# Four transformer batches and their experts: two stages, or batch b's layers beside batch b-1's experts

## The edit

There is one static order of events for the whole program, `ORDER`, and every engine goes through it and issues its part of each event. Batch 0's layers stand alone, with the splitting of all expert weights (`prep`) among them: each chunk's weights are loaded once, split by ACT and POOL, and both parts stored to DRAM. For batches 1 to 3, the layer events of batch b have between them the expert events of batch b-1, three per chunk (`e` with k = 0, 1 and 2: first up product, second up product, down product of two chunks earlier), laid out by a number in us that each layer event carries. Batch 3's experts come at the end, alone. The experts load the split weights chunk by chunk, once per batch, through rings of three and two buffers. The down product now has the activations as weights and 256 columns of the down weights as the moving side, and sums all 24 chunks of a batch in two PSUM banks; DVE adds them to the residual once. The experts hold banks 4 to 7 of PSUM; from batch 1 on the layers have two slots of two banks, in batch 0 they have four. The value products go for two pairs of heads together, into 128 output partitions, after both pairs' scores. SiLU is made from Tanh. The expert chain has one buffer each for hx, gx, tx, rx, yx.

```diff
+CHUNKS = SHARED + HID // P
+STEPS = B * CHUNKS + 2
+WC = 4 * P + D
+R13, R2, RR = 3, 2, 2
...
+U_BANK, G_BANK, SUM_BANK = 4, 5, 6
...
+def layer_events(b):
...
+    def rounds(s, t):
+        for i in range(2):
+            for u in range(TJ):
+                add(0.9, "sst", b, 2 * s + i if s is not None else None, 2 * t + i if t is not None else None, u)
+            if s is not None:
+                add(0, "aux", b, 2 * s + i)
...
+    for g in range(NG + 1):
+        rounds(g if g < NG else None, g - 1 if g else None)
+        if g + 1 < NG:
+            add(0.5, "tk", b, g + 1)
+            add(0.5, "tq", b, g + 1)
+        if g < NG:
+            add(1.0, "tsq", b, g)
+        if g:
+            add(0.8, "pv", b, g - 1)
+            add(1.0, "to", b, g - 1)
+    add(1.5, "tz", b)
+    add(1.2, "wo", b)
+    add(0, "ln", b, 1)
+    add(5.5, "turn", b, 1)
...
+    return ev
...
+    preps = [("prep", n) for n in range(CHUNKS)]
+    spare = False
+    for _, e in layer_events(0):
+        out.append(e)
+        out += extra.get(e, [])
+        spare |= e == ("sst", 0, 6, 4, 3)
+        if spare and preps and e[0] in ("sst", "tk", "tq", "tsq", "pv", "to", "tz", "up", "qk1", "v1", "s1", "tp", "ctx"):
+            out.append(preps.pop(0))
+    return out + preps
...
+def expert_events(n):
+    out = [("e", n, k) for k in range(3)]
+    if n >= CHUNKS + 1 and (n - CHUNKS - 1) % CHUNKS == 0:
+        out.append(("out", (n - CHUNKS - 1) // CHUNKS))
+    return out
+
+
+def program_order():
+    order = first_events()
+    steps = [e for n in range(STEPS) for e in expert_events(n)]
+    at = 0
+    for b in range(1, B):
+        events = layer_events(b)
+        idle = sum(i for i, _ in events)
+        n = 3 * CHUNKS
+        seen = 0.0
+        upto = at
+        due = at + n + (b > 1)
+        routed = False
+        for i, e in events:
+            seen += i
+            while upto < at + n * seen / idle - 0.5 and upto < due:
+                if steps[upto] == ("e", (b - 1) * CHUNKS + SHARED + 1, 0) and not routed:
+                    break
+                order.append(steps[upto])
+                upto += 1
+            order.append(e)
+            routed |= e[0] == "tp2"
+        order += steps[upto:due]
+        at = due
+    return order + steps[at:]
+
...
+def slots():
...
+    for e in ORDER:
+        kind = e[0]
+        if kind in EXPERT or not (kind in READ or kind in ("sst", "down", "tl")):
+            continue
+        b = e[1] if len(e) > 1 else 0
+        ways = 4 if b == 0 and kind not in ("logits",) else 2
+        if kind == "tl" and e[1] == 0:
...
+        for part in ("s", "t") if kind == "sst" else ("",):
+            if part and e[2 if part == "s" else 3] is None:
+                continue
+            n += 1
...
+                n += 1
+            slot[e, part] = n % ways
+            held[e, part] = had.get(slot[e, part])
+            had[slot[e, part]] = (e, part)
+    return slot, held
...
+                elif kind == "prep":
+                    n = e[1]
+                    if n + 1 < CHUNKS:
+                        if n:
+                            sp.wait_ge(l_pool, value(GP, ("prep", n - 1)))
+                        load_raw(n + 1)
+                    sp.wait_ge(l_pool, value(GP, e))
+                    source = pw[:, n % 2].bitcast(F32)
+                    sp.dma_start(w13_d[n].rearrange("p (l n) -> p l n", l=2), source[:, :, 0:4 * P])\
+                        .then_inc(w_kept[n % 2], 16)
+                    sp.dma_start(w2_d[n].rearrange("p (l n) -> p l n", l=2), source[:, :, 4 * P:WC])\
+                        .then_inc(w_kept[n % 2], 16)
+                elif kind == "ering":
+                    sp.wait_ge(l_vector, value(VE, ("tern", 2)))
+                    sp.wait_ge(l_psum, value(PE, ("cb",)))
+                    for n in range(R13):
+                        load_w13(n)
+                    for n in range(R2):
+                        load_w2(n)
...
+                elif kind == "e":
+                    n, k = e[1:]
+                    if k == 0:
+                        if n + 1 < B * CHUNKS and (n + 1) % CHUNKS >= SHARED + RR:
+                            sp.wait_ge(e_pool, value(GP, e))
+                            load_routing(n + 1)
+                    elif k == 1 and n + R13 < B * CHUNKS:
+                        sp.wait_ge(e_psum, value(PE, e))
+                        load_w13(n + R13)
+                    elif k == 2 and R2 <= n < B * CHUNKS:
+                        sp.wait_ge(e_psum, value(PE, e))
+                        load_w2(n)
...
+                elif kind == "prep":
+                    n = e[1]
+                    pool.wait_ge(l_scalar, value(SC, e))
+                    pool.tensor_tensor(pw[:, n % 2, 1], raw[:, n % 2], pw[:, n % 2, 0].bitcast(F32), ALU.subtract)\
+                        .then_inc(l_pool, 1)
...
+                elif kind == "e" and e[2] == 0:
+                    n = e[1]
+                    if n >= 2:
+                        pool.wait_ge(e_scalar, value(SC, ("e", n - 1, 2)))
+                        pool.tensor_tensor(ys[:, n % 2, 1], yx[:], ys[:, n % 2, 0].bitcast(F32), ALU.subtract)\
+                            .then_inc(e_pool, 1)
+                    if 0 < n <= B * CHUNKS and routed(n - 1):
+                        pool.wait_ge(routing_loaded[(n - 1) % RR], 16 * routing_turn(n - 1))
+                        pool.wait_ge(e_vector, value(VE, ("e", n - 1, 2)))
+                        pool.tensor_tensor(rx[:], gx[:], routing[:, (n - 1) % RR], ALU.mult).then_inc(e_pool, 1)
...
+                elif kind == "e":
+                    n, k = e[1:]
+                    if k == 1 and 0 < n <= B * CHUNKS:
+                        if n >= 2:
+                            dve.wait_ge(e_pool, value(GP, ("e", n, 0), 1))
+                        if routed(n - 1):
+                            dve.wait_ge(e_scalar, value(SC, ("e", n, 0)))
+                            dve.wait_ge(e_pool, value(GP, ("e", n, 0)))
+                            dve.scalar_tensor_tensor(yx[:], tx[:], 1.0, rx[:], ALU.add, ALU.mult).then_inc(e_vector, 1)
+                        else:
+                            dve.wait_ge(e_vector, value(VE, ("e", n - 1, 2)))
+                            dve.tensor_copy(yx[:], gx[:]).then_inc(e_vector, 1)
+                    elif k == 2 and n < B * CHUNKS:
+                        if n:
+                            dve.wait_ge(e_vector, value(VE, ("e", n, 1)))
+                        dve.wait_ge(e_scalar, value(SC, ("e", n, 1)))
+                        if routed(n):
+                            dve.wait_ge(e_psum, value(PE, ("e", n, 1)))
+                            dve.tensor_tensor(gx[:], ps[:, G_BANK], hx[:], ALU.mult).then_inc(e_vector, 1)
+                        else:
...
+                elif kind == "out":
+                    b = e[1]
+                    dve.wait_ge(e_psum, value(PE, ("e", CHUNKS * b + CHUNKS + 1, 2)))
+                    for g in range(2):
+                        rows = xres[:, b % 2, 2 * g:2 * g + 2]
+                        dve.tensor_tensor(rows, by_tokens(SUM_BANK + g), rows, ALU.add).then_inc(e_vector, 1)
...
+                elif kind == "prep":
+                    n = e[1]
+                    act.wait_ge(raw_loaded[n % 2], 16 * (n // 2 + 1))
+                    if n >= 2:
+                        act.wait_ge(w_kept[n % 2], 32 * (n // 2))
+                    act.activation(pw[:, n % 2, 0], raw[:, n % 2], ACT.Copy).then_inc(l_scalar, 1)
...
+                elif kind == "e":
+                    n, k = e[1:]
+                    if k == 0 and 0 < n <= B * CHUNKS and routed(n - 1):
+                        act.wait_ge(e_vector, value(VE, ("e", n - 1, 2)))
+                        act.activation(tx[:], gx[:], ACT.Tanh, scale=0.5).then_inc(e_scalar, 1)
+                    elif k == 1 and n < B * CHUNKS:
+                        act.wait_ge(e_psum, value(PE, ("e", n, 0)))
+                        if n:
+                            act.wait_ge(e_vector, value(VE, ("e", n - 1, 2)))
+                        if routed(n):
+                            act.activation(hx[:], ps[:, U_BANK], ACT.Copy).then_inc(e_scalar, 1)
...
+                elif kind == "sst":
+                    b, s, p, u = e[1:]
+                    if s is not None:
+                        bank = bank_of(e, "s")
...
                             rows = slice(HS * h, HS * (h + 1))
...
+                            pe.matmul(ps[:, bank + h, 0:P * (u + 1)], q1[rows, s % 2, P * u:P * (u + 1)],
+                                      keys[rows, s % 4, 0:P * (u + 1)], start=True, stop=False)
+                    if p is not None:
+                        to = bank_of(e, "t")
+                        free(e, "t")
+                        if u == 0:
+                            q = ("tsq", b, p // 2)
...
+                elif kind == "pv":
+                    b, g = e[1:]
+                    free(e)
+                    if g == 0:
```

(192 more changed lines are left out.)

1814 lines of the change are left out of this document (749 added, 1065 removed), and 6 rows, old and new, of the table kind.

## The program it belongs to

```python
x = x + attn0(_layernorm(x))      # 16 heads, causal, T = 512
x = x + ffn0(_layernorm(x))       # ternary weights, 256 -> 1024 -> 256
x = x + attn1(_layernorm(x))      # one head, width 256, biases
# the experts, on _layernorm(x):
scores = sigmoid(gate_w @ x) + gate_b
weights, indices = top_k(scores, 4);  weights = weights / weights.sum(-1)
shared_out = silu(x @ w1_shared) * (x @ w3_shared) @ w2_shared        # 256 -> 176 -> 256
h3 = silu((x @ w1_routed) * (x @ w3_routed))                          # each of 16 experts
routed_out = sum over experts of (h3 @ w2_routed) * router_probs
x = x + shared_out + routed_out
```

## Where the time went without the edit

| | |
|---|---|
| median of 3 runs | 1099.67 us (1092.37 to 1104.7) |
| profiled execution, its own time | 1097.01 us |
| profiled execution, span | 1095.2 us |
| PE busy | 1002.8 us (92%) |
| PE weight loads | 725.0 us (66%) |
| DVE, ACT, POOL busy | 537.0, 492.3, 298.2 us (49%, 45%, 27%) |
| mean granted TensorE clock | 0.96 |
| DMA | 52.70 MB, mean 48 GB/s |

### Its profile

How to read it: one execution, slowest core, us unless ns; L and a number is a source line. 1 busy time by engine, 2 the same in 40 slices (tenths; PEclk the granted TensorE clock), 3 DMA queues, 4 the chain that set the end, 5 groups by cost and what they waited for, 6 DMA issues and landing times. The chain is left out here.

```text
span 1095.2 us, 15599 instructions
## 1 busy us (share of the span) xinstructions
PE 1002.8 (92%) x5480; PEld 725.0 (66%) x5480; DVE 537.0 (49%) x1101; ACT 492.3 (45%) x809; POOL 298.2 (27%) x279
## 2 busy tenths in 40 slices
PE   5989899999898997989998896989999999999996
PEld 4544688444687543876445684868888888888885
DVE  3474456542466643465543355334445444544544
ACT  3553344454344543444553342334445444444542
POOL 5143141000331000411000503433444443444431
PEclk9898899999899999899998997989999999999999
DMA  4010000100101001001001011653221333223302
GB/s 149 31 39 1 20 1 20 39 1 1 34 1 50 9 1 32 3 1 58 1 1 14 0 59 57 108 163 107 75 76 61 105 105 89 81 70 75 105 1 78
DMA packets 26101, 52.70 MB, mean 48 GB/s; under 512 B 1920, under 2 KB 20992, under 8 KB 22720
## 3 DMA queue, kind: packets, MB, share of 16 engines
q1 hardware_dynamic: 24704, 46.30, 14.5%
q10 hardware_dynamic: 1344, 5.64, 2.1%
HBM read 42.10 MB, written 5.64 MB: 44 GB/s over the span
## 5 line engine op out<-in xcount | busy, mean ns | idle before, releaser
L1307 POOL TENSOR_TENSOR ys<-y,ys 128x512 fp32r<-128x512 f32 x96 | 124.4, 1296 | 238.6 <-ACT ys L1346 238.6
L573 DVE TENSOR_REDUCE negm<-ps 128x2 f32<-128x256 f32 (+3 forms) x128 | 104.6, 821 | 124.2 <-PE ps L1032 123.7
L1432 PE MATMUL ps<-xt,w_odd 128*128 128x512 f32 x576 | 144.6, 401 | 5.0 <-DVE y L1392 5.0
L1432 PE MATMUL ps<-xt,big 128*128 128x512 f32 x576 | 140.6, 394 | 0.6 <-PEq L177 0.6
L1432 PEld LDWEIGHTS ps<-xt,w_odd 128*128 128x128 f32 x576 | 109.7, 191 | 31.9 <-DVE y L1392 5.5
L1432 PEld LDWEIGHTS ps<-xt,big 128*128 128x128 f32 x576 | 109.1, 190 | 25.2 <-issue 1.0
L810 ACT ACTIVATE pt<-ps 128x1024 f32<-128x1024 f32 (+3 forms) x128 | 89.3, 704 | 75.3 <-PE ps L1035 74.9
L1386 DVE TENSOR_TENSOR gate<-ps,h 128x512 f32<-128x512 f32 x88 | 60.9, 692 | 124.6 <-ACT h L1334 124.6
L1346 ACT ACTIVATE ys<-y 128x512 fp32r<-128x512 f32 x96 | 60.7, 632 | 92.0 <-DVE y L1392 84.2
L402 POOL TENSOR_TENSOR vareps<-mv,epsc 128x2 f32<-128x2 f32 x32 | 6.9, 217 | 343.8 <-DVE mv L515 343.8
L1392 DVE TENSOR_TENSOR y<-routing,act_h 128x512 f32<-128x512 f32 x88 | 64.9, 737 | 72.6 <-ACT act_h L1336 64.1
(11 more groups left out here) (172 smaller groups left out, 1568.1 us busy)
## 6 DMA issues: line engine op xcount, KB each, us to landing
routing<-routing_kept SPq DMA_DIRECT2D x22, 1024.0 KB
wstage<-w_in SPq DMA_DIRECT2D x36, 256.0 KB, 3.1
xt<-xt ACTq DMA_DIRECT2D x4, 1024.0 KB, 4.6
xin<-x_in SPq DMA_DIRECT2D x4, 512.0 KB, 4.4
x_kept<-xres SPq DMA_DIRECT2D x4, 512.0 KB, 2.9
x<-x_kept SPq DMA_DIRECT2D x1, 2048.0 KB, 27.6
out<-x SPq DMA_DIRECT2D x4, 512.0 KB, 3.8
stage<-wqkv_in SPq DMA_DIRECT2D x2, 768.0 KB, 4.8
```

Source lines behind the costliest of these rows:

```text
L573: dve.tensor_reduce(negm[:, p % 2, u], ps[:, 2 * s:2 * s + 2, 0:P * (u + 1)], X, ALU.max, negate=True).then_inc(max_done, 1)
L1307: pool.tensor_tensor(ys[:, n % 4, 1], y[:, n % 2], ys[:, n % 4, 0].bitcast(F32), ALU.subtract)\
L1432: mm = pe.matmul(ps[:, 3 * r + k], w13s[slot][:, l, k, kh, P * s:P * (s + 1)], xt4[:, 2 * KH * c + KH * q + kh], start=i == 0, stop=i == l ...
```

## Timing with the edit

Slower: a run takes 4.2% more time than it did.

The changed kernel took 1144.28 us, the median of four runs (1143.89 to 1145.89), against 1097.24 us for the kernel before (now the median of four runs; the table above had three of them): a ratio of 1.0425, 95% interval 1.0361 to 1.049. It is slower by 47 us, and outside the range of the forecast.

A forecast was written before the change was run, and what follows sets the result against it. PE was taken to bound the kernel, busy 1002.83 of 1095 us. Span: 1095 - 62 + 30 + 10 + 4 + 3 - 10 - 5 = 1065 us; median 5 us more, 1070 us, range 1025 to 1125.

The forecast's parts named there:

- The splitting may hold the stage up by some 10 us: Batch 0's attention and feed-forward: 24 low parts of 768 columns, estimated at 1.9 us of POOL each, may add 10 us.
- the 30 us of idle time before 197 us: Batch 0, alone before and after: 30.2 us of PE's 92.2 us idle time, not open to filling by expert products.
- The clock should return 5 us: Last batch's second half: PE's clock, 0.85 there before the change, should recover, saving 5 us.
- Expert products can fill at most 62 us, and 30 come back: PE's idle time outside batch 0: expert products fill at most 62 us; bare waits for maxima return 30 us.
- The waits for maxima: Layers from batch 1, two PSUM slots: 14 bare score events per batch at about 0.7 us, 30 us in all.
- the narrower down products: Expert stage's down matmuls, made narrower by the change: priced at 3 us more.
- The way I gave for a slower outcome: Shared order makes pieces and layers wait for activation chains: 0.5 us at 216 pieces, 108 us, giving about 1130 us.
- I give the value products a quarter: 10 us: Attention's value products, 93.0 us of PE: overlap of four 32-partition groups could save up to 40 us; 10 us counted.

## Looking back

### Why the prediction was wrong

**The outcome and its cause.** The forecast was 1070 us, in a range of 1025 to 1125; the kernel took 1144.3 us against 1097.2 us before. The main cause is batch 0, the stage in which nothing is mixed. It grew by some 70 us: its last product, for the logits that route the tokens to experts, began at 263.2 us instead of 194.6 us. Two things put into the common order of all engines hold it. The 24 steps that split the expert weights cost 41 us: with them left out the kernel took 1103.1 us. Of this, a run with the steps on ACT and POOL but without their loads and stores (1124.2 us) assigns 21 us to the steps on the engines and 20 us to the chain of transfers. Two ternary weight steps of DVE cost 27 us more: with the splitting out and these two later, the kernel took 1076.1 us, faster than before by 1.8%. These are costs in this sequence of removal; moving the ternary steps alone was not tried. All three of these runs put copies from DRAM to DRAM in the place of the split stores. With them the DMA share was 1.0 from 60 to 105 us, and POOL's reductions, which the ternary steps need, took 10.5 to 12.6 us instead of about 7. So the 41 us are more likely too small than too large, and the 27 us too large. Their sum, 68 us, does account for what batch 0 lost: with both removed, its logits product began at 195.9 us.

**Where the sum missed.** The forecast span was 1065 us, the profiled one 1142.4 us. PE's idle time in batch 0 was 111.9 us where the sum has 40 (30 as before and 10 for the splitting); its idle time behind batch 0 was 90 us where the sum has 34; its work was 940 us where the sum has 991. That is 72 and 56 us too little, and 51 us too much.

**"The splitting may hold the stage up by some 10 us".** This is the term that failed: 10 us forecast, 41 us measured. I priced a step by POOL's 1.9 us, which was right (1.90 us in the mean), and saw it as work beside idle engines. In the trace, the step is a loop over three engines and a transfer: issue of the stores 1.1 us, load 4.3, ACT 0.85, POOL 1.8, in all 8.3 us per turn, in which two steps are made. ACT executes in its own order, so while it waited 58.0 us for these loads it made no exponentials for the attention.

**A term that was missing: the ternary steps.** I took the 30 us of idle time before 197 us as given. But DVE makes three ternary weight matrices in batch 0, and POOL prepares each in a chain: about 6 us before a reduction over the partitions, 7 us until its result is read, then 7.2 us for a comparison, some 22 us from one matrix to the next. In the kernel before, seven score units lay between DVE's first and second step; the new order leaves two. So DVE came to the second step at 58.05 us, long before its input. It isn't the shorter value products that brought it there so early: with these 25 us longer over the whole kernel, PE's wait at this step was 18.4 us, much the same as the 19.2 us here. DVE and POOL in the kernel before, from their orders of time, and then DVE in the one after:

```profile
72.16 7.18 POOL L458 TENSOR_SCALAR below<-stage,tnhalf 128x2048 bf16<-128x2048 f32 x1
...
74.35 5.02 DVE L579 CAST big<-negm 128x8 fp32r<-128x8 f32 x1
...
79.49 2.35 DVE L587 SCALAR_TENSOR_TENSOR tgate<-stage,thalf,below 128x2048 fp32r<-128x2048 f32 x1
```

```profile
75.39 2.35 DVE L760 SCALAR_TENSOR_TENSOR tgate<-stage,thalf,below 128x2048 fp32r<-128x2048 f32 x1 [17.34 <-POOL below L638]
```

The step runs at nearly the same time in both. After, DVE stood there for 17.3 us and PE, in want of a maximum, for 19.2 us. Before, DVE had work until 74.35 us. Then it too lost some 5 us, in another way: a cast of 128x8, which takes 0.17 us elsewhere, lasted 5.02 us and ended as POOL's comparison did, and PE waited 4.4 us.

**"The clock should return 5 us".** It went the other way in batch 0: PE was busy 24.9 and 22.2 us of two stretches of 60 us, and the granted clock there was 0.64 and 0.56, near 1.2 GHz, the lower of its two levels, where before it was 0.91 and more. The Trainium skill, TensorE: Matmul & The Clock Gate, Part 1, says that the clock depends on how busy PE has recently been; the trace agrees. In the mixed stage it was 0.98 in the mean, as in the expert stage before; the last batch's layers, at 0.85 before, are in it, so this part of the forecast held.

**"Expert products can fill at most 62 us, and 30 come back".** The direction was right and the size was not. From batch 0's logits product on, PE stood idle for 62 us before and for 90 us after (78.9 in the mixed stage, 11.2 at the end), where I had forecast 34. The waits for maxima, which I priced at 30 us for the smaller number of PSUM slots, came to 20.4 us, in 24 waits of at most 1.2 us. What I had not priced is the experts' own chain behind the layers' work. Nor was the expert products' own price right: I gave 3 us for the narrower down products, and PE was busy 162.9 us with them instead of 149.1; the same 1152 up products took 304.1 us instead of 285.2, for which I have no cause. The waits of PE in the mixed stage of the changed kernel:

```profile
PE ps L1152 <- DVE negm L789: 20.4, 24, 1.2
PE ps L1345 <- POOL ys L670: 17.3, 6, 6.4
PE ps L1334 <- DVE gx L919: 10.6, 4, 3.4
PE ps L1086 <- DVE prob L717: 6.3, 3, 2.1
```

One of the six waits of the second line, in order of time:

```profile
407.68 0.63 ACT L1057 ACTIVATE ys<-yx 128x512 fp32r<-128x512 f32 x1
...
413.82 0.20 POOL L573 TENSOR_TENSOR vareps<-mv,epsc 128x2 f32<-128x2 f32 x1 [11.52 <-DVE mv L689]
...
415.75 1.26 POOL L670 TENSOR_TENSOR ys<-yx,ys 128x512 fp32r<-128x512 f32 x1
...
417.15 1.07 PE L1345 MATMUL ps<-w,ys 128*128 128x256 f32 x7 [2.53 <-POOL ys L670]
```

The high part was ready at 408.3 us. POOL, idle for 11.52 us, stood at the layers' norm, which is ahead in its order, and began the low part 7.4 us late. Still, this design needs the mixing: with the expert events in one block per batch the kernel took 1333.7 us. The way I gave for a slower outcome, that pieces wait for their chains in the mixed stage, is therefore present but is not the cause of the loss: from batch 0's logits product to the end the changed kernel took 879.2 us, 21 us less than the kernel before (900.6), and the three runs with the splitting or its transfers left out took 876.5 to 878.2 us. The forecast had a gain of 40 us there.

**"I give the value products a quarter: 10 us".** They gave more: 93.0 us of PE before, 41.8 us after. With the two pairs one behind the other in the same place they took 67.3 us and the kernel 1165.9 us, so the turns among four groups of output partitions are worth some 22 us of the time. The rest of the gain, 93.0 to 67.3 us, was not taken apart. The Trainium skill, TensorE: Matmul & The Clock Gate, Part 3, says that matmuls in different tiles of the array run concurrently; this agrees in kind, at a factor of 1.6 (67.3 over 41.8) for four groups against two. That gain beyond the forecast was luck in this sum, and made the loss look smaller than it is.

**More traffic of the expert weights was no cause.** The changed kernel moves 138.9 MB instead of 52.7. In the run without the splitting it was still 129.5 MB, and the kernel took 1103.1 us, and 1076.1 us with the ternary steps later. In the last batch's experts, which load 219 GB/s, PE waited once for a load, for 4.5 us.

### What to carry to other kernels

When several engines walk through one static order, a step is priced by what each of its engines waits for and by what stands behind it there, not by its busy time: 1.9 us of POOL behind a 4.3 us load cost the kernel 41 us over 24 steps. Before events are laid out anew, ask which chain among them has a duration of its own (here POOL's 22 us per ternary matrix), and place its consumers by that time: two score units after the last one were too few where seven had been enough. And keep loads ahead of every wait for a result: a load that is issued behind an earlier step's store puts its whole latency into the loop, which here is worth about 20 us. A splitting with its loads further ahead was not tried.

An experiment that leaves a part out can put a load of its own on the chip. Look at what it adds before its difference is called the price of that part.

### What the runs showed that I had not expected

- Unmixed, the same matmuls of the changed kernel kept PE busy 109 us longer (1048.9 against 940.0 us) at a mean granted clock of 0.82 instead of 0.924: more than the 86 us that the added idle time cost by itself.
- After POOL's reduction over the partitions (0.40 us busy in the profile), the next instruction that reads its result began about 7 us later each time in the changed kernel, with no releaser shown, and where nothing else held it up there was a gap of about 6 us before the reduction. Where copies from DRAM to DRAM held the DMA share at 1.0, the 7 us became 10.5 to 12.6 us, in six of six cases. In the changed kernel:

```profile
46.31 0.18 POOL L628 TENSOR_SCALAR tscale<-abstot 128x1 f32<-128x1 f32 x1 [7.27 <-issue]
...
60.16 0.40 POOL L625 PARTITION_ALL_REDUCE abstot<-abssum  x1 [5.96 <-issue]
67.47 0.18 POOL L628 TENSOR_SCALAR tscale<-abstot 128x1 f32<-128x1 f32 x1 [6.91 <-issue]
```

- A small cast of DVE can last as long as a large instruction of POOL. Of 128x8 and 0.17 us elsewhere, it took 2.43, 5.02 and 0.99 us in batch 0 of the kernel before, and once 1.65 us in that of the one after. All four ended within 0.05 us of the end of an instruction of POOL, three of them comparisons of 7.18 us. DVE's maxima beside the same comparisons took what they always do (1.23 us at 73.09 us in the kernel before).
- Value matmuls with 32 output partitions took 67.3 or 41.8 us of PE for the same 512 instructions, by nothing but their order, and 93.0 us where they stood between the scores.
